# Moving projection, routing, scatters and experts between units of an attention and mixture-of-experts layer

### What is the reference?

```python
xn = layernorm(x)                                   # x: (4, 1024, 128)
q, k, v = split(xn @ w_qkv)                         # 16 heads of size 8
att = softmax(where(causal, q @ k.T / sqrt(8), -inf)) @ v
att = att @ w_proj + b_proj
top_logits, top_idx = top_k(xn @ Wg.T, 2)           # 8 experts
gates = scatter(softmax(top_logits), top_idx)
h = gelu(xn @ W1[e] + b1[e])                        # 128 -> 512, exact gelu
y = sum_e gates[e] * (h @ W2[e] + b2[e])            # 512 -> 128
out = x + att + y
```

### What was edited?

The transposes of token groups 5 to 7 (512 tokens each) and the last six parts of values and logits move from the setup into unit 0, and the router's steps from steps 1 to 7 of unit 0 to step 9 of unit 0 and steps 0 to 8 of unit 1. The 64 scatters begin at step 9 of unit 1 and are spread over 20 steps rather than 24; VectorE sets the triangles to zero in units 2 and 3 rather than 1 and 2. The experts run in 11 units from unit 4. Warm matmuls of the setup write a bank of the scores and wait for nothing: 28 rather than 6 before the first maximum, and 2 ahead of each further one of the 18. A cleared piece is written as 6 neighbouring slots a partition, where it was 6 single ones.

```diff
--- before.py
+++ after.py
@@ -72,7 +72,7 @@
 HALF_M = HG * 3
 EARLY_M = 18
 
-FFN_UNIT = list(range(3, UNITS - 1))
+FFN_UNIT = list(range(4, UNITS - 1))
 GROUP_OF = {u: f for f, u in enumerate(FFN_UNIT)}
 NGRP = len(FFN_UNIT)
 FIRST = [NBLK * f // NGRP for f in range(NGRP + 1)]
@@ -80,8 +80,8 @@
 
 NORM_TILES = [range(0, 4), range(4, 8)] + [range(TPB * b, TPB * b + TPB) for b in range(1, B)]
 PIECES = 13
-SCATTERS = (1, 2)
-SCATTER_FROM, SCATTER_STEPS = 8, 24
+SCATTERS = (2, 3)
+SCATTER_FROM, SCATTER_STEPS = 19, 20
 VECTOR_NORMS = 3
 BESIDE_M = 3
 ROUTE = 12
@@ -136,10 +136,12 @@
     parts += [("qk", 0, j, c) for c in range(2) for j in range(2)]
     parts += [("relay", 0)] + [("fetch", e) for e in range(E)] + [("relay", 1)]
     parts += [("vg", 0), ("stats", 2), ("vg", 1), ("vg", 2), ("stats", 3), ("norm", 2), ("norm", 3)]
-    parts.append(("warm", -1, 0, 6))
+    parts.append(("warm", -1, 0, 28))
     early = maxima()[:EARLY_M]
     for i, x in enumerate(early):
         parts.extend(AHEAD.get(i, []))
+        if i > 0:
+            parts.append(("warm", -1, i, 2))
         parts.extend(with_negations([x]))
         if i + 1 == HALF_M + 1:
             parts.append(("rows", 0, 0))
@@ -148,22 +150,29 @@
 
 
 
-AHEAD = {0: [("xt", 2)], 2: [("xt", 3)], 4: [("stats", 4), ("norm", 4), ("vg", 3)], 6: [("vg", 4)], 7: [("vg", 5)],
-         8: [("xt", 4)], 10: [("xt", 5)], 12: [("vg", 6)], 13: [("vg", 7)], 14: [("vg", 8)], 16: [("xt", 6)],
-         EARLY_M: [("xt", 7), ("vg", 9), ("vg", 10), ("vg", 11)]}
+AHEAD = {0: [("xt", 2)], 2: [("xt", 3)], 5: [("stats", 4), ("norm", 4), ("vg", 3)], 8: [("vg", 4)], 11: [("vg", 5)],
+         EARLY_M: [("xt", 4)]}
 
 BESIDE = {
-    (0, 0): [("relay", 2), ("w1", 0), ("clear", 0), ("clear", 1)],
-    (0, 1): [("route", 0), ("route", 1), ("w1", 1), ("clear", 2), ("clear", 3)],
-    (0, 2): [("route", 2), ("route", 3), ("w1", 2), ("w1_out", 0), ("clear", 4), ("clear", 5)],
-    (0, 3): [("route", 4), ("gate",), ("prefix",), ("w1", 3), ("w1_out", 1), ("clear", 6), ("clear", 7)],
-    (0, 4): [("route", 5), ("route", 6), ("w1_out", 2), ("clear", 8), ("clear", 9)],
-    (0, 5): [("route", 7), ("route", 8), ("w1_out", 3), ("clear", 10), ("clear", 11)],
-    (0, 6): [("route", 9), ("route", 10), ("w1", 4), ("clear", 12)],
-    (0, 7): [("route", 11), ("w1", 5), ("w1_out", 4)],
-    (0, 8): [("w1", 6), ("w1_out", 5)],
-    (0, 9): [("w1", 7), ("w1_out", 6)],
-    (1, 0): [("w1_out", 7), ("bias_out",)],
+    (0, 0): [("vg", 6), ("relay", 2), ("w1", 0), ("clear", 0), ("clear", 1)],
+    (0, 1): [("xt", 5), ("w1", 1), ("clear", 2), ("clear", 3)],
+    (0, 2): [("vg", 7), ("w1", 2), ("w1_out", 0), ("clear", 4), ("clear", 5)],
+    (0, 3): [("vg", 8), ("w1", 3), ("w1_out", 1), ("clear", 6), ("clear", 7)],
+    (0, 4): [("xt", 6), ("w1_out", 2), ("clear", 8), ("clear", 9)],
+    (0, 5): [("vg", 9), ("w1_out", 3), ("clear", 10), ("clear", 11)],
+    (0, 6): [("xt", 7), ("w1", 4), ("clear", 12)],
+    (0, 7): [("vg", 10), ("w1", 5), ("w1_out", 4)],
+    (0, 8): [("vg", 11), ("w1", 6), ("w1_out", 5)],
+    (0, 9): [("route", 0), ("route", 1), ("w1", 7), ("w1_out", 6)],
+    (1, 0): [("route", 2), ("route", 3), ("w1_out", 7), ("bias_out",)],
+    (1, 1): [("route", 4), ("gate",)],
+    (1, 2): [("prefix",)],
+    (1, 3): [("route", 5)],
+    (1, 4): [("route", 6)],
+    (1, 5): [("route", 7), ("route", 8)],
+    (1, 6): [("route", 9)],
+    (1, 7): [("route", 10)],
+    (1, 8): [("route", 11)],
 }
 
 
@@ -248,7 +257,7 @@
             parts.append(("columns", n // G4, 0))
         if s == NS - 1 and n == UNITS - 1:
             parts.append(("project", B - 1, 0))
-        if (n, s) in ((2, 3), (2, 7)):
+        if (n, s) in ((3, 3), (3, 7)):
             parts.append(("load_up", 0) if s == 3 else ("load_down", 0))
         if f == 0 and s == 2:
             parts.append(("load_rows", 0))
@@ -568,7 +577,7 @@
                     i = part[1]
                     sp.wait_ge(zrow_zero, 1)
                     sp.wait_ge(dest_set, 2)
-                    sp.dma_start(xs.rearrange("(g v p) c -> g p v c", p=P, v=SPARE)[i], zrow).then_inc(xs_zero, 16)
+                    sp.dma_start(xs.rearrange("(g p v) c -> g p v c", p=P, v=SPARE)[i], zrow).then_inc(xs_zero, 16)
                 elif what == "rows":
                     n, c = part[1:]
                     sp.wait_ge(aux_a, A_AFTER[part])
@@ -927,13 +936,16 @@
                 elif what == "warm":
 
                     unit = NEXT_AUX[part]
-                    if unit:
-                        aux_free(unit)
+                    if part[1] < 0:
                         src = kT[0] if part[2] < 0 else wh
                         if part[2] == -3:
                             pe.wait_ge(zeroed, 1)
                         for _ in range(part[3]):
-                            nc.tensor.matmul(bank(unit)[:, 0:FILL], src[:, 0:P], src[:, 0:FILL], start=True, stop=True)
+                            nc.tensor.matmul(sc[1][:, 1, 0:FILL], src[:, 0:P], src[:, 0:FILL], start=True, stop=True)
+                    elif unit:
+                        aux_free(unit)
+                        for _ in range(part[3]):
+                            nc.tensor.matmul(bank(unit)[:, 0:FILL], wh[:, 0:P], wh[:, 0:FILL], start=True, stop=True)
                 elif what == "turn":
                     n, c = part[1:]
                     pe.wait_ge(ot_evac, EVAC["evacuate", n, c] + 1)
@@ -1204,7 +1216,7 @@
     c[:, K_BLK:K_BLK + NBLK] = np.arange(NBLK)
     for k in range(TOPK):
         c[:, K_DEST + NT * k:K_DEST + NT * k + NT] = TOPK * (P * np.arange(NT)[None, :] + np.arange(P)[:, None]) + k
-    c[:, K_DEST + TOPK * NT:] = TOPK * TOK + P * np.arange(SPARE)[None, :] + np.arange(P)[:, None]
+    c[:, K_DEST + TOPK * NT:] = TOPK * TOK + np.arange(SPARE)[None, :] + SPARE * np.arange(P)[:, None]
     return c
```

### Where does the old version spend its time?

One profiled execution on the slowest core, in us unless ns is written; L12 is line 12 of the kernel. 1 busy time (PEld: TensorE's weight loads), 2 busy tenths in 40 slices (PEclk: granted clock), 3 DMA queues, 4 the chain that ended last, 5 costly groups with the idle time before them and its releaser, 6 DMA issues.

```text
span 752.8 us, 14474 instructions
## 1 busy us (share of the span) xinstructions
PE 669.2 (89%) x4866; PEld 390.8 (52%) x4866; DVE 527.3 (70%) x1797; ACT 441.9 (59%) x656; POOL 267.6 (36%) x431
## 2 busy tenths in 40 slices
PE   6799776869788999988999999988999999999986
PEld 5574433334334665645665555545565555555533
DVE  5758876657564677778667686777676776877666
ACT  4223443634435677767566775767675766776654
POOL 5813146545560324222332323222433233333411
PEclk9555586987856999999898999999998999999989
DMA  6651974133343754536242433536351606340075
GB/s 157 196 107 25 217 182 114 45 84 103 107 94 99 204 158 100 166 81 177 60 109 86 119 118 102 157 83 173 89 155 35 188 33 148 114 113 12 26 189 151
DMA packets 99289, 87.93 MB, mean 117 GB/s; under 512 B 13296, under 2 KB 86704, under 8 KB 99216
## 3 DMA queue, kind: packets, MB, share of 16 engines
q1 hardware_dynamic: 94320, 76.69, 38.8%
q0 software_dynamic: 4544, 9.35, 3.7%
q10 hardware_dynamic: 352, 0.97, 0.5%
HBM read 49.79 MB, written 20.80 MB: 94 GB/s over the span
## 4 chain that ended last, share of the span: by engine, by line
PE 64%; DVE 19%; ACT 8%; issue 6%; DMA 2%; another core or an unknown queue 1%; ACTq 0%; SPq 0%; DVEq 0%
PE ov L923 17%; PE aux L886 13%; PE aux L984 10%; DVE junk L1123 6%; ACT probs L791 3%; DVE maxes L1121 3%; PE aux L936 3%; PE sc L840 3%; PE aux L941 2%; PE sc L906 2%; PE sc L841 2%; PE sc L842 2%; DVE xrow L1184 2%; PE aux L964 1%
## 5 line engine op out<-in xcount | busy, mean ns | idle before, releaser
L791 ACT ACTIVATE probs<-sc 128x1024 f32<-128x1024 f32 (+1 forms) x320 | 286.9, 941 | 193.5 <-PE sc L906 169.0
L1123 DVE CUSTOM_DVE_ANT_0 junk<-aux,cst 128x128 bf16<-128x128 f32 (+3 forms) x512 | 220.3, 486 | 35.8 <-PE aux L886 29.7
L886 PE MATMUL aux<-kT,qT 32*128 32x512 f32 (+3 forms) x768 | 204.6, 457 | 45.4 <-DVE maxes L1123 11.5
L1121 DVE TENSOR_REDUCE maxes<-aux 128x1 f32<-128x512 f32 x256 | 163.3, 683 | 46.3 <-PE aux L886 40.0
L707 POOL TENSOR_SCALAR_AFFINE_SELECT probs<-probs 128x256 f32<-128x256 f32 x224 | 88.6, 410 | 284.8 <-ACT probs L791 278.7
L923 PE MATMUL ov<-probs,v 128*32 128x512 f32 (+3 forms) x1536 | 177.3, 553 | 0.6 <-POOL probs L707 0.5
L886 PEld LDWEIGHTS aux<-kT,qT 32*128 32x128 f32 x768 | 92.4, 203 | 135.2 <-issue 34.2
L906 PE MATMUL sc<-qT,kT 32*128 32x512 f32 (+3 forms) x768 | 145.1, 433 | 6.3 <-DMA qT<-mT 3.8
L722 POOL DMA_INDIRECT ys<-ysb,back x78 | 75.6, 969 | 105.1 <-DVE ysb L1171 60.3
L984 PEld LDWEIGHTS aux<-w2all,hid 128*128 128x128 f32 x624 | 78.5, 197 | 39.4 <-DVE maxes L1121 22.6
L984 PE MATMUL aux<-w2all,hid 128*128 128x128 f32 x624 | 90.5, 290 | 0.3 <-DVE kql L1060 0.3
(11 more groups left out here) (121 smaller groups left out, 603.2 us busy)
## 6 DMA issues: line engine op xcount, KB each, us to landing
w1b<-w_scr SPq DMA_DIRECT2D x39, 512.0 KB, 4.5
w2all<-in_L_ffn_W SPq DMA_DIRECT2D x39, 256.0 KB
xs<-ysb SPq DMA_DIRECT2D x13, 387.0 KB, 8.8
kT<-kqh SPq DMA_DIRECT2D x32, 128.0 KB
w_scr<-w1b SPq DMA_DIRECT2D x8, 512.0 KB
qT<-kqh SPq DMA_DIRECT2D x30, 128.0 KB
xrow<-in_L_attn_x SPq DMA_DIRECT2D x7, 512.0 KB, 6.8
xsin<-xs SPq DMA_DIRECT2D x9, 387.0 KB
```

The costliest lines, as they stand in the source:

```text
L791: nc.scalar.activation(probs[:, s % 2, 2 * half:2 * half + 2, 0:cols], pair(part)[:, :, 0:cols], ACT.Exp).then_inc(sc_done, 1)
L886: last_ = nc.tensor.matmul(bank(part)[:, at:at + cols], qT[n % 3][rows, P * i:P * i + P], kT[n % 3][rows, k0:k0 + cols], start=True, stop= ...
L1121: last_ = nc.vector.reduce_max(dst, src, axis=AX.X)
L1123: last_ = nc.vector.tensor_tensor_reduce(out=junk[:, AUXI[part] % 3, at:at + cols], in0=src, in1=cmask[:, W - cols:W], scale=1.0, scalar=L ...
```

### How fast was the old version?

| what | value |
|---|---|
| time, median of 3 runs | 753.24 us (752.43 to 758.3) |
| the profiled execution | 754.76 us, span 752.8 us |
| mean granted TensorE clock | 0.884 |
| busy: PE, PE weight load, DVE, ACT, POOL | 669.2, 390.8, 527.3, 441.9, 267.6 us |
| warm matmuls (L936) | 173, 49.3 us |
| scatters to the slots (L699) | 64, first at 110.22 us, last at 224.48 us |

### What was expected?

TensorE was taken as the limit from unit 4 on, over 90% busy at nearly full clock, but not before. 753 us plus 20 for a unit without experts, less 29 from setup and units 0 and 1, gave 744 us, range 728 to 762.

### What happened to the run time?

Run time went up by 1.4%.

The changed kernel is slower. A first timing of 10 executions gave a median of 771.05 us (755.66 to 778.5) against 751.26 us, with a ratio of 1.0142 (95% interval 1.0073 to 1.0211); a second one of 6 executions on another chip gave 762.11 us against 751.38 us, ratio 1.0108 (1.0047 to 1.017). The medians alone give 1.026 and 1.014. The ratios leave out the executions that lie over 1.5% above a kernel's fastest, in the first timing seven of the ten of the changed kernel, at mean clocks of 0.868 to 0.882 against 0.895 to 0.900. The profiled execution took 759.46 us, its span is 757.4 us.

What follows compares the result with a forecast made beforehand.

Steps and rivals of the forecast that it cites:

- 29 us returned in setup and units 0 and 1: Setup, unit 0 and unit 1: all the time the change was to take away, 29 us.
- Unit 1 loses its scatters and the stalls beside them, and gets the router's short steps: about 8 us: Unit 1: scatters and stalls leave, the router's short steps arrive; a gain of about 8 us.
- Denser scatters in units 2 and 3 and the clearing in long pieces I count as nothing.: Units 2 and 3, and the clears: denser scatters and long pieces were given no effect on the time.
- In exchange a whole unit with no expert appears: One more unit without experts, estimated at 46 us, against 26 us returned in later units: net cost 20 us.
- perhaps 13: Setup: the 16 tiles that leave are worth about 11 us, with the transposes perhaps 13 us.
- about 8 us: Setup and unit 0: 40 us at a granted clock of 0.54 could give back about 8 us.
- The warm matmuls between the maxima should lift the clock in the setup and unit 0: Setup and unit 0: warm matmuls raise the granted clock from 0.54, which could give back about 8 us.
- The way to the other side: Strongest case against a gain: only unit 1's 8 us stand against the 20, 765 us; slower by over 1%: 0.22.
- The moved tiles lengthen unit 0 by what the setup saves: Unit 0, in the case against a gain: the moved tiles cost there all that the setup saves.
- The fill costs TensorE time without lifting the clock: In the case against a gain: the fill takes TensorE time and the clock does not rise.
- The named time, 765 us: Whole kernel: the time if the case against a gain came true, 765 us.

### Why was the prediction wrong?

The prediction was 744 us, from 753 by 20 us for one more unit without experts and 29 us returned in setup and units 0 and 1. Measured were 1.1 to 1.4% more than before instead of 1.2% less. All lengths of units below run from a unit's first negated maxima to those of the next; unit 0's holds the end of the setup. At the start of unit 2 the changed kernel was 11.0 and 15.6 us ahead in its two profiled executions, where the prediction had 29, and units 2 to 4 then took back 10.9 and 14.8.

The main cause: the moves that go with a shorter setup come in a chain, and each pushes the next one later. The moved values and logits put the router off by a unit, the router the scatters, the scatters the experts. Added one by one to the kernel before, later experts alone made 1.0037 of the time (0.9998 to 1.0076), later scatters with them 1.0121, and the later router with both 1.0293. In the changed kernel the scatters begin 37 us later than before and end 29 us later. Shorter setup, tiles in unit 0, long clears and warm matmuls together take 1.5 to 1.8% off again by the ratios, and 1.1 to 1.4% stay; by the plain medians they take between nothing and 1.2%.

- **"Unit 1 loses its scatters and the stalls beside them, and gets the router's short steps: about 8 us" gained. This step failed most.** The scatters' half was right: without scatters and without the router unit 1 took 42.6 us, 8 less than the 50.6 before. But the router's steps are not short for the unit that holds them. Moved alone, with scatters and experts already late, they took 11.4 us from unit 0 and added 16.6 us to unit 1, and the kernel as a whole went from 1.0121 to 1.0293. In the changed kernel unit 1 takes 53.1 us, 2.5 more than before, and 49.3 us, 1.3 less, in a second execution: instead of 8 us it returns nothing that is clear of noise. The prediction took the steps' leaving as room for the moved tiles in unit 0 and priced their arrival in unit 1 at next to nothing. VectorE's busy time shows them: with the move it falls from 40.8 to 28.5 us in unit 0 and rises from 31.5 to 39.4 us in unit 1. Why unit 1 grows by 16.6 us there and by 10.5 and 6.7 us in the changed kernel stays open; the granted clock in that unit was 0.83 without the router, 0.61 there, and 0.71 and 0.79 in the changed kernel.
- **"Denser scatters in units 2 and 3 and the clearing in long pieces I count as nothing."** The long clears were not tried by themselves. The scatters cost about 0.8% of the time by the middle of the ratios, 1.0037 to 1.0121, whose intervals overlap. The stages are clearer: with the scatters later, and with them the triangles that VectorE takes over, unit 3 grew from 41.7 to 54.4 us and unit 4, which must wait for the scattered rows, from 45.6 to 52.9, against 10.3 and 1.6 us less in units 1 and 2. This is where the changed kernel's lead of 13.4 us at the start of unit 4 is gone by the start of unit 5. Beside the scatters the engines stand still at times without a releaser in the profile: in unit 3 of the changed kernel ScalarE waited 19.3 us in three such stretches, and in the kernel with the experts alone late, whose scatters end in mid-unit, 5.3 us in one. What holds the engines there stays open.
- **"In exchange a whole unit with no expert appears", net cost 20 us.** Mis-sized the other way: later experts alone cost 3.4 us of the median, not clear of noise. The estimate took the new unit as added and no unit as shortened, but unit 3, which had held the first group's blocks beside the last scatters, got shorter by 11 us without them (52.9 to 41.7), and unit 4 longer by only 8. The later blocks were over-priced as well: in units 5 to 14 six fourth blocks instead of three, at 4.9 us each, make 14.7 us, and against the kernel before the changed one lost 4.7 and 5.4 us from the start of unit 5 to its end.
- **The setup worth "perhaps 13", and the clock in setup and unit 0 "about 8 us".** Unit 1 began 13.5 us earlier instead of 21. Up to there the runs give every term. Without the setup's added warm matmuls the first triangle of unit 0 came at 46.48 us, 13.3 us earlier than before (59.77): the setup's size was right. With them it came at 50.25 us, so they cost 3.8 us. From it to unit 1 the kernel took 28.1 us with the router gone and the tiles still in the setup, 38.2 before, so the router's leaving gave 10.0 us; with the tiles it took 34.2 us, so they, with the long clears, cost 6.0 us (4.7 in a second execution). 13.3 less 3.8 less 6.0 plus 10.0 is the 13.5. The prediction had the tiles in unit 0 at nothing.
- **"The warm matmuls between the maxima should lift the clock in the setup and unit 0", and the clock would give time back.** In the setup they lift it: in the first 40 us the granted clock is 1.00 with them, 0.80 without (0.78 before). In unit 0 they do not: 0.69 and 0.72 with them, 0.73 without. And up to unit 1 no time came back: the first negated maxima stood at 41.0 us with them and at 40.7 us without, the first triangle 3.8 us later. With more fill in units 0 to 3 the clock of unit 1 rose from 0.71 to 0.86, but units 0 to 3 took 199.0 us instead of 197.1, and the kernel took 1.0143 of the time before. That the engines wait for each other there, and that the clock only follows, would fit; what the added matmuls cost and the clock gave was not separated. The Trainium skill, page "TensorE: Matmul & The Clock Gate", section "Terms", puts the penalty of a slow clock at the throttled time times one minus the passed share of pulses. By that rule, as an estimate, unit 0 of the changed kernel, 43.4 us at 0.69 and so about 27 us of it at half clock, would lose some 13 us; no run here shows that such a sum can be had back: with more fill unit 0's clock stayed at 0.70, and units 1 to 3, where it rose, took 153.7 us as before the fill.
- **The way to the other side.** "The moved tiles lengthen unit 0 by what the setup saves": by about half of it, 4.7 to 6.0 us of the 9.5 by which unit 0 began earlier; the router's leaving hid this. "The fill costs TensorE time without lifting the clock": so it was in unit 0, while the setup's clock rose, to no use. The named time, 765 us, was close to what came, partly by luck: unit 1's 8 us did not come either, and the later experts cost less than the 20 us that it kept.

### What carries over to other kernels?

When work moves from a stage, price its arrival in the new stage with the same care as its leaving, and follow everything that waits for it: here the router pulled scatters and experts behind it, and a lead of 13 us was gone where the scattered rows were first read. A low granted clock in a stage whose engines wait for each other can be a sign of the waiting; fill that raised it here did not shorten the stages. Compare two schedules by marks that both have in every unit, and see at which mark a lead is lost; take a second mark where two changes fall between the same two, as the router's leaving and the tiles' arrival did in unit 0.

### What did the runs show of the hardware?

While GpSimd issued indirect DMAs one after the other (1.27 us apart, 128 rows of 516 bytes each), TensorE, VectorE and ScalarE sometimes stood still together. In the changed kernel all three were idle from 191.81 to 197.10 us and from 227.84 to 232.10 us, in the kernel before from 123.22 to 126.40 and from 191.16 to 194.67 us, with 55 and 47 GB/s of DMA traffic in the changed kernel's two stretches. The first of the stretches before outlasts its series of DMAs, which ended at 124.76 us. TensorE's entry at the end of the stretch from 191.81 us, on its timeline of the changed kernel:

```profile
197.85 0.79 PE L895 MATMUL aux<-kT,qT 32*128 32x512 f32 x1 [6.39 <-issue]
```

It waited for nothing that the profile shows. In the kernels here such stretches of over 1 us beside the scatters sum to 6 to 13 us, 8.0 in the kernel before and 11.7 and 13.1 in the changed one; between 60 and 700 us neither of these two kernels has one elsewhere. No load of instructions lies in the changed kernel's two long ones (the nearest came at 182.82, 211.16, 222.15 and 234.04 us). The cause was not tried.
